# Rows turned by transposing transfers instead of TensorE, and the router's product in fp16 halves

**Profile.** How to read it: one execution, slowest core, us unless ns; L and a number is a source line. 1 busy time by engine, 2 the same in 40 slices (tenths; PEclk the granted TensorE clock), 3 DMA queues, 4 the chain that set the end, 5 groups by cost and what they waited for, 6 DMA issues and landing times.

```text
span 926.5 us, 24436 instructions
## 1 busy us (share of the span) xinstructions
PE 881.2 (95%) x8296; PEld 781.1 (84%) x8297; DVE 726.5 (78%) x1573; ACT 611.5 (66%) x839; POOL 297.1 (32%) x225
## 2 busy tenths in 40 slices
PE   0889999999999999999999899999999999999996
PEld 0678888878888888888889789999999999898875
DVE  6999999999999999999999675755555555555553
ACT  3999999989899999999985433444433334443332
POOL 1000000605005031050224474555555445554432
PEclk9999999999999999999999999999999999999999
DMA  9734757497797868888667853332333222232222
GB/s 341 293 125 169 255 178 236 138 350 174 222 352 180 306 232 196 300 218 265 244 171 301 277 98 51 53 47 46 51 51 51 50 45 45 45 51 41 48 36 24
DMA packets 62266, 147.29 MB, mean 159 GB/s; under 512 B 13792, under 2 KB 39776, under 8 KB 52352
## 3 DMA queue, kind: packets, MB, share of 16 engines
q1 hardware_dynamic: 46448, 127.53, 42.8%
q0 software_dynamic: 15760, 19.02, 12.8%
HBM read 115.33 MB, written 31.19 MB: 158 GB/s over the span
## 4 chain that ended last, share of the span: by engine, by line
PE 68%; DVE 14%; DMA 9%; ACT 5%; issue 3%; SPq 1%; POOLq 0%; ACTq 0%; DVEq 0%
PE PS L1483 7%; PE PS L1485 7%; PE PS L1522 7%; PE PS L1524 7%; PE PS L1523 7%; PE PS L1484 7%; PE PS L1327 6%; PE PS L1346 6%; PE PS L1359 6%; PE PS L1339 6%; DVE W L884 4%; DMA out<-x1t 3%; DMA W<-adj_u 2%; DMA W<-w_split 2%; DVE W L915 2%
## 5 line engine op out<-in xcount | busy, mean ns | idle before, releaser
L774 ACT ACTIVATE R<-PS,b 128x256 f32<-128x256 f32 (+1 forms) x320 | 126.5, 446 | 242.4 <-PE PS L1485 241.7
L581 POOL DMA_INDIRECT out<-stage,dest x71 | 123.7, 1743 | 163.8 <-DVE stage L1187 96.9
L546 POOL DMA_INDIRECT table<-entry,slots x64 | 93.1, 1455 | 243.7 <-DVE slots L1013 225.9
L1522 PE MATMUL PS<-W,R 128*128 x568 | 155.0, 273 | 2.3 <-issue 2.3
L1485 PE MATMUL PS<-R,W 128*128 128x256 f16 (+1 forms) x608 | 156.9, 261 | 0.0
L1483 PE MATMUL PS<-R,W 128*128 128x256 f16 (+1 forms) x608 | 156.7, 261 | 0.0
L1484 PE MATMUL PS<-R,W 128*128 128x256 f16 (+1 forms) x608 | 155.9, 260 | 0.0
L1524 PE MATMUL PS<-W,R 128*128 x568 | 154.8, 273 | 0.0
L1523 PE MATMUL PS<-W,R 128*128 x568 | 154.8, 273 | 0.0
L884 DVE SCALAR_TENSOR_TENSOR W<-W 128x2048 f16<-128x2048 f32 x64 | 145.7, 2282 | 3.7 <-ACT W L653 3.6
L1339 PE MATMUL PS<-R,W 128*128 128x257 f16 x1024 | 121.7, 275 | 2.9 <-ACT R L627 2.9
(11 more groups left out here) (207 smaller groups left out, 1253.7 us busy)
## 6 DMA issues: line engine op xcount, KB each, us to landing
W<-adj_u SPq DMA_DIRECT2D x64, 1024.0 KB, 8.1
stage<-w_all SPq DMA_DIRECT2D x32, 512.0 KB, 6.2
W<-w_split SPq DMA_DIRECT2D x12, 1024.0 KB, 8.2
w_split<-stage_h SPq DMA_DIRECT2D x24, 256.0 KB, 3.4
w_split<-stage_l SPq DMA_DIRECT2D x24, 256.0 KB, 3.6
W<-x SPq DMA_DIRECT2D x4, 1024.0 KB, 10.3
x1t<-x SPq DMA_DIRECT2D x16, 256.0 KB, 2.9
xn_rows<-xnt_hl SPq DMA_DIRECT2D x16, 256.0 KB, 7.5
```

The source lines that it names most:

```text
L774: ins = act.activation(h32[:, f * n:(f + 1) * n], h1[q][:, (f % 2) * n:(f % 2 + 1) * n], ACT.Relu, scale=H_UP / (W_UP * CUR_UP), bias=b1[: ...
L1522: pe.matmul(o, hh[b][:, fs], w2h, start=(f == 0), stop=False)
```

**Starting point.**

| what | value |
|---|---|
| time, median of 3 (lowest to highest) | 924.48 us (923.8 to 927.39) |
| profiled execution: time, span | 928.64 us, 926.5 us |
| granted TensorE clock, mean over the span | 0.996 |
| TensorE, VectorE, ScalarE busy in the span | 881.2, 726.5, 611.5 us |
| chain that ended last: TensorE, VectorE, DMA, ScalarE | 68%, 14%, 9%, 5% |
| 400 to 500 us (adjacency stage): TensorE, VectorE, ScalarE busy, DMA share | 100.00, 96.09, 89.28 us, 0.72 |
| 600 to 700 us (expert stage): TensorE, VectorE, ScalarE busy, DMA share | 100.00, 57.08, 39.22 us, 0.31 |

**Computes.**

```python
# x: 4096 x 256, adj: 4096 x 4096 (about 0.1% off the diagonal is positive), 8 experts, 2 chosen
head = (adj > 0) / max(sqrt(sum of (adj > 0) per row), 1e-12)
inc  = adj + head
x    = x + (inc @ layernorm(x)) / sum of inc per row
xn   = layernorm(x)
p    = softmax(xn @ router_w.T)                 # 4096 x 8
w, i = top_k(p, 2); w = w / (sum(w) + 1e-9)
h    = relu(xn @ w1[e].T + b1[e])               # 256 -> 1024
x    = x + sum over the 2 chosen e of w * (h @ w2[e].T + b2[e])
```

**Modification.** Transposing transfers, issued by SyncE from SBUF to SBUF, turn the rows of expert tiles 8 to 39 straight from the gathered halves into the matmuls' operand, one for each 128 rows; tiles 0 to 7 are turned as they were. SyncE issues the lists of tokens six tiles ahead, between these transfers. For the first 14 of 16 pairs of router rows, two such transfers turn the halves in `xnt_hl`; the router's weights are split into high and low halves, and eight fp16 matmuls of 16 columns a pair make the logits, high and low weights apart, which VectorE adds. This product stands behind the first half of the mask pass of the next tile. The last two pairs keep the fp32 turn, copy and product. ScalarE's exponentials and VectorE's first choice move behind other work of their tile.

```diff
+TURNED = 8
+ROUTED = NPAIR - 2
...
-        xnT = sb("xnT", [P, 2 * D])
+        xnT_hl = sb("xnT_hl", [P, 2, 2 * DC, P], F16)
+        xnT = xnT_hl[:, :, :, :].rearrange("p u k r -> p (u k r)").bitcast(F32)
+        rw_hl = sb("rw_hl", [P, DC, 2, E], F16)
...
+        def rows_in(m, b):
+            j = 2 * m + b
+            if isinstance(j, int):
+                return 16 * sum(rows_of(i) // P for i in range(TURNED + b, j + 1, 2))
+            return 16 * SUB * (m - TURNED // 2 + 1)
...
                 sp.wait_ge(rows_low_ready, p + 1)
+                if p < ROUTED:
+                    wait(sp, logits_ready, p)
+                    for half in range(2):
+                        sp.dma_start_transpose(out=xnT_hl[:, half, :, :], in_=xnt_hl[:, half, :]).then_inc(xnT_in, 16)
                 sp.dma_start(xn_rows[rows, :].rearrange("(u p) d -> p u d", u=2),
...
+            def turn_rows(m, b):
+                j, k = 2 * m + b, row_buffer(m, b)
+                n = rows_of(j)
+                waits_apart(sp, (xg_in[k], gathered(j) if isinstance(j, int) else 16 * SUB * (m - 1)),
+                            (h1_ready, 4 * (j - 1)))
+                turned_rows = xs[b][:, 0:2 * DC * n].rearrange("p (k r) -> p k r", k=2 * DC)
+                for s in range(n // P):
+                    sp.dma_start_transpose(out=turned_rows[:, :, s * P:(s + 1) * P], in_=xg[k][:, s, :]
+                                           ).then_inc(xs_in[b], 16)
...
+            for j in range(EARLY, TURNED + EARLY):
+                load_list(j // 2, j % 2)
+            with sp.Fori(TURNED // 2, PAIR_LAST - EARLY // 2) as m:
+                for b in range(2):
+                    load_list(m + EARLY // 2, b)
+                    turn_rows(m, b)
...
                 else:
-                    waits_apart(pool, (tok_ready, j + 1), (xt_ready, j - 1))
+                    waits_apart(pool, (tok_ready, j + 1), (xs_in[b], rows_in(m - 1, b)))
...
                 wait(act, rows_out, 32 * p)
+                wait(act, xnT_in, 32 * min(p, ROUTED))
...
             def exps(q):
                 act.wait_ge(z_ready, q + 1)
-                act.activation(ez[:, :, :], z[:, :, :], ACT.Exp).then_inc(exp_ready, 1)
+                up = 1.0 if q == NQ - 1 else W_UP * CUR_UP
+                act.activation(ez[:, :, :], z[:, :, :], ACT.Exp, scale=1 / up).then_inc(exp_ready, 1)
...
-                if t % 2 and t >= 3:
-                    copy_turned((t - 3) // 2)
+                if t == NT - 1:
+                    copy_turned(ROUTED)
...
             def less_max(q):
                 dve.wait_ge(logits_ready, 2 * q + 2)
-                then(dve.tensor_reduce(mx[:, :], logits, AX, ALU.max))
-                dve.tensor_tensor(z[:, :, :], logits, by_e(mx[:, :]), ALU.subtract).then_inc(z_ready, 1)
+                of = logits
+                if 2 * q < ROUTED:
+                    of = prob2[:, :, :]
+                    then(dve.tensor_copy(of, logits_hl[:, :, 1, :]))
+                    then(dve.tensor_tensor(of, of, logits, ALU.add))
+                then(dve.tensor_reduce(mx[:, :], of, AX, ALU.max))
+                dve.tensor_tensor(z[:, :, :], of, by_e(mx[:, :]), ALU.subtract).then_inc(z_ready, 1)
...
+            def split_router(pair, at, quad):
+                wait(pe, xnT_in, 32 * (pair + 1))
+                if at == 0:
+                    wait(pe, z_ready, quad)
+                if isinstance(pair, int) and pair == 0:
+                    pe.wait_ge(rw_ready, 1)
+                for u in range(2):
+                    for k in range(2 * DC):
+                        ins = pe.matmul(logits_hl[:, 2 * at + u, :, :], xnT_hl[:, u, k, :], rw_hl[:, k % DC, :, :],
+                                        start=(k == 0), stop=(k == 2 * DC - 1))
+                ins.then_inc(logits_ready, 1)
...
                 mask_pass(q, r, 0)
+                if r == 0:
+                    split_router(2 * q - 2, 0, q - 1)
+                if r == 2 and not first:
+                    split_router(2 * q - 1, 1, q - 1)
                 mask_pass(q, r, 1)
...
-                if r == 1 and not first:
-                    turn(2 * q - 1)
-                if r == 3:
+                if r == 3 and last:
                     turn(2 * q)
...
-                if r == 1 and not first:
-                    router(2 * q - 1, 1, q - 1)
-                if r == 3:
+                if r == 3 and last:
                     router(2 * q, 0, q)
...
             def hidden(m, b, between=None, expert=None):
-                wait(pe, xs_ready, j + 1)
+                if isinstance(j, int) and j < TURNED:
+                    wait(pe, xs_ready, j + 1)
+                else:
+                    wait(pe, xs_in[b], rows_in(m, b))
...
             def step(m, b):
                 hidden(m, b)
-                if more:
-                    x_turn(*((m, 1) if b == 0 else (m + 1, 0)))
+                following = 2 * m + b + 1
+                if isinstance(following, int) and following < TURNED:
+                    x_turn(following // 2, following % 2)
```

More of the change, by code:

```diff
@@ L199, in moe_gnn_kernel @@
         jump = sb("jump", [P, E])
-        early_past = sb("early_past", [1, EARLY, E])
-        early_jump = sb("early_jump", [1, EARLY, E])
+        early_past = place[0:1, :, :, :].rearrange("p c u e -> p (c u) e")[:, 0:EARLY, :]
+        early_jump = oh[0:1, :, :, :].rearrange("p c u e -> p (c u) e")[:, 0:EARLY, :]
         row0 = sb("row0", [1, TILES])
@@ L235, in moe_gnn_kernel @@
         early_xT = PS[:, 7, :].bitcast(F16)
-        logits = PS[:, 6, 0:4 * E].rearrange("p (u e) -> p u e", u=4)
-        rank = PS[:, 6, 4 * E:8 * E]
+        logits_hl = PS[:, 6, 0:8 * E].rearrange("p (u h e) -> p u h e", u=4, h=2)
+        logits = logits_hl[:, :, 0, :]
+        rank = PS[:, 6, 8 * E:12 * E]
         rank_u = rank.rearrange("p (u e) -> p u e", u=4)
-        total = PS[:, 6, 8 * E:9 * E]
+        total = PS[:, 6, 12 * E:13 * E]
         h1 = [PS[:, q, :] for q in range(4)]
@@ L292, in moe_gnn_kernel @@
         xnT_ready = sem("xnT_ready")
+        xnT_in = sem("xnT_in")
+        rw_high_ready = sem("rw_high_ready")
+        rw_ready = sem("rw_ready")
         logits_ready = sem("logits_ready")
@@ L304, in moe_gnn_kernel @@
         xs_ready = sem("xs_ready")
+        xs_in = [sem(f"xs_in{b}") for b in range(2)]
         b1_ready = sem("b1_ready")
@@ L499, in _ @@
             sp.wait_ge(table_put, 16 * (8 * NQ + 1))
[L500 to L506, removed]
+            for j in range(EARLY, TURNED + EARLY):
[4 more added lines that the diff above has]
+                    turn_rows(m, b)
+            for j in range(2 * PAIR_LAST - EARLY, TILES):
+                if j + EARLY < PAIRS:
+                    load_list((j + EARLY) // 2, (j + EARLY) % 2)
+                elif j + EARLY < TILES:
+                    sp.wait_ge(tiles_ready, 6)
+                    load_single_list(j + EARLY)
+                turn_rows(j // 2, j % 2)
             sp.wait_ge(y_put, puts_before(TILES))
@@ L564, in gather @@
                     waits_apart(pool, (tok_ready, j + 1), (xt_ready, j - 3))
+                elif isinstance(j, int) and j < TURNED + 2:
+                    waits_apart(pool, (tok_ready, j + 1), (xt_ready, j - 3))
                 else:
-                    waits_apart(pool, (tok_ready, j + 1), (xt_ready, j - 1))
+                    waits_apart(pool, (tok_ready, j + 1), (xs_in[b], rows_in(m - 1, b)))
                 if isinstance(j, int) and j == EARLY:
@@ L604, in _ @@
             put(1, 1)
-            with pool.Fori(4, PAIR_LAST) as m:
+            step(TURNED // 2)
+            with pool.Fori(TURNED // 2 + 1, PAIR_LAST) as m:
                 step(m)
@@ L698, in rows_high, with router_high @@
                 wait(act, rows_out, 32 * p)
+                wait(act, xnT_in, 32 * min(p, ROUTED))
                 act.activation(xnt_hl[:, :, 0:D], xnt[:, :, :], ACT.Copy, scale=CUR_UP).then_inc(rows_high_ready, 1)
             def copy_turned(p):
-                act.wait_ge(turn_ready, p + 1)
-                wait(act, logits_ready, p)
-                act.activation(xnT[:, :], turned, ACT.Copy).then_inc(xnT_ready, 1)
+                act.wait_ge(turn_ready, p - ROUTED + 1)
+                act.wait_ge(logits_ready, p)
+                act.activation(xnT, turned, ACT.Copy).then_inc(xnT_ready, 1)
             def exps(q):
                 act.wait_ge(z_ready, q + 1)
-                act.activation(ez[:, :, :], z[:, :, :], ACT.Exp).then_inc(exp_ready, 1)
+                up = 1.0 if q == NQ - 1 else W_UP * CUR_UP
+                act.activation(ez[:, :, :], z[:, :, :], ACT.Exp, scale=1 / up).then_inc(exp_ready, 1)
+            def router_high():
+                act.wait_ge(small_in, 48)
+                act.activation(rw_hl[:, :, 0, :], rw[:, :, :], ACT.Copy, scale=W_UP).then_inc(rw_high_ready, 1)
             act.preload_act_table_set("natural_log_exp_and_others")
@@ L744, in _ @@
```

(77 more changed lines are left out.)

**Estimate beforehand.** The prediction took TensorE to bound the kernel in both stages. From 924.5 us it took 12.7 us for the expert stage and 5.5 us for the adjacency stage, giving 906 us; it predicted 907 us, range 895 to 925 us.

**Effect.** The edit cost 1.6% of the run time.

The kernel became slower: 940.2 us (937.91 to 940.9, 4 runs) against 925.12 us, a ratio of 1.0156, 95% interval 1.0128 to 1.0184. The profiled execution took 940.9 us, with a span of 939.1 us.

What follows compares the result with a forecast made beforehand.

Steps and rivals of the forecast that it cites:

- the router's part, forecast at 5.5 us less: Adjacency stage: fp32 turns and router products replaced by small 16-bit matmuls, 0.8 us net, fourteen times, 11 us, counted as 5.5.
- The expert stage was forecast at 12.7 us less: Expert stage, tiles 8 to 39: 220 turns leave, worth 0.46 us for eight; the whole 12.7 us expected as gain.
- I count only half: Adjacency stage: half the 11 us gain counted, since VectorE is 96% busy and gets extra work, and transfers may come late.
- Bound by TensorE: Both stages: TensorE is 100% busy, so time comes back only as its work is removed and nothing replaces it.
- The other side: Adjacency stage: transfers queue behind loads, 2.5 us longer in 14 pairs; TensorE stands 35 us, kernel near 936; slower 0.15.

**Why the prediction was wrong.**

The main cause of the measured 15 us: the two transfers of each router pair are issued behind two adjacency loads of 1 MB in the same queue, land 7.9 us after issue (median), and TensorE, which takes its work in order, stands 34.1 us in front of the router's product, 2.6 us on average in 13 places. With the expert stage's part alone the kernel took 913.21 us, 10.7 us less than before; so the router's part, forecast at 5.5 us less, cost 25.8 us. Moved ahead of those loads, the same transfers landed in 3.9 us, the waits fell to 5.8 us, and the kernel took 919.44 us. With the product itself placed some 10 us later, the waits were gone and it took 914.29 us.

- The expert stage was forecast at 12.7 us less, the 220 turns at 0.46 us for eight, all of it gained. The mechanism held and the size nearly: with that part alone the kernel took 10.7 us less (923.89 to 913.21), and the stage was 400.5 us long against 411.3 in a kernel that left it as before. The profile of before has 413.7 us, but 2 us of that lie in its first eight tiles, which the change does not touch. There the rows are wanted long after the transfers can be issued.
- The step that failed is "I count only half" of 11 us for the adjacency stage. The prediction saw that the product is wanted 7.4 us after the low halves are done and that row stores issued at that place need 7.5 us to land, and let this only halve a gain. It should have priced it as a wait. It left out that two transfers follow each other, each keeping the queue 1.6 us: in the longest wait, 1.63 us of the first issue and 10.92 us from the second issue to its landing make the 12.6 us that the operand took. It left out, too, that the clock falls after the longer waits (granted 0.50 behind the one of 5.1 us, where 16 matmuls took 3.39 us instead of 1.92; about 9 us in all), and that VectorE, which needs the mask pass's counts, stands with TensorE (6.5 us there). The work taken off TensorE was even more than forecast, since the eight small matmuls displace 0.21 us and not 0.45: 14.6 us instead of 11.
- "Bound by TensorE" failed for that stage as well. TensorE was 100% busy from 400 to 500 us, but VectorE was 96% busy in small pieces and waited some 4 us in 400. Taking 9.0 us of TensorE's work out of the kernel before, and nothing else, gave 3.2 us. With the product moved late, the 14.6 us that TensorE lost of its work gave nothing: that kernel took 914.29 us, the one with the expert stage's part alone 913.21. In neither order that was tried, then, did the 5.5 us counted come.
- The other side was named with the right place and price: the transfers queue behind the loads, TensorE stands 2.5 us in each of 14 pairs, and the kernel ends near 936 us (measured: 2.6 us on average in 13 waits, 940.2 us). It was given a chance of 0.15; with a slack of 7.4 us, a landing of 7.5 us and two transfers in a row, the prediction's own rows made it the likelier case. That the total came so near is in part luck: the 9 us of slower matmuls were left out, and the 3.6 us more of saved work made up for some of them.
- That turning itself is slow was not claimed, and is not the cause: plain copies of the same size at the same place landed after 7.6 us, and TensorE stood 31.6 us (one run). The Trainium skill, Advanced Engine Details and Errata, section X-Bar Transpose (TRN2), says that on this chip transposing DMAs are as fast as regular ones. By landing behind the loads the trace agrees (7.9 against 7.6 us); by issue it does not (1.6 against 0.6 us of SyncE's queue).

Not separated: whether the transfers behind the loads wait for their turn in the queue or share the DMA engines with the loads; and how much of the later loads' cost, in the kernel with the transfers ahead of them, could be had back by another order of the queue. That VectorE is the other bound is read from the waits; no run took work off VectorE.

**What to carry to other kernels.**

Before work moves from an engine to a transfer, compare the transfer's whole way (every issue ahead of it, and the landing time of a transfer at that place of that queue) with the time until an in-order engine wants it; where they are equal, expect a wait, not a smaller gain. Put the consumer later, where other work can go first, or the transfer ahead of the bulk loads. And "100% busy" on one engine proves no gain from relieving it while another beside it is 96% busy and hardly waits: look at that engine's waits. Before two profiles are set against each other stage by stage, see how far each lies from its kernel's median: here the one of before was 4 us long, 2 us of it in a part of the expert stage that the change left alone.

**What the runs showed of the hardware.**

- A transposing transfer of 128 x 512 fp16 from SBUF to SBUF kept SyncE's queue 1.2 us at least (1.6 in the median behind loads, up to 5.1 in the kernel with the product later); a plain copy of the size 0.6 us. The same transfer landed in 3.9 us ahead of two 1 MB loads, and in 7.9 us behind them (medians).
- The transfers come in small pieces: 83 of them brought the packets from 62,266 to 107,423, 544 each on average, nearly all under 512 B. The expert stage's DMA share rose from 0.31 to 0.44 (600 to 700 us), and TensorE stayed 100% busy there.
- TensorE's granted clock was 0.50 (1.2 GHz) for the 2 us behind a stand of 5.1 us, and 1.00 (2.4 GHz) from 446 to 450 us. Five of the 13 stands were followed by slower matmuls, which cost about 9 us on top of the 34.1 us of waits.
